# The first attention of a twelve-layer program rebuilt with transposed scores and two exponentials per wide key block

### Which function is being tuned?

```python
B, L, D, H = (32, 64, 512, 32)   # as drawn; here x has 1024 tokens in one batch
HD = D // H
q = (x @ Wq.T + bq).reshape(b, l, h, hd).transpose(0, 2, 1, 3)
k = (x @ Wk.T + bk).reshape(b, l, h, hd).transpose(0, 2, 1, 3)
v = (x @ Wv.T + bv).reshape(b, l, h, hd).transpose(0, 2, 1, 3)
scores = jnp.einsum('bhqd,bhkd->bhqk', q, k) / math.sqrt(hd)
scores = jnp.where(causal, scores, -jnp.inf)
att = jax.nn.softmax(scores, axis=-1)
out = jnp.einsum('bhqk,bhkd->bhqd', att, v)
out = out.transpose(0, 2, 1, 3).reshape(b, l, d)
return out @ Wo.T + bo            # added to x
```

### What was edited?

ATT1 gets code of its own on every engine and is no longer in groups and phases. Keys and queries are projected with the channels on partitions for all 1024 tokens, eight heads at a time. The high and low parts of each head are moved by DMAs into operand tiles: query rows hold high, low and high, key rows high, high and low, so that one matmul gives the full product. Each head's scores are made twice. First as before, rows of queries, through a ring of two PSUM banks, for the row maxima alone. The maxima are transposed, and a DMA writes them as two more rows of the query operand, against key rows of -1. Then the transposed scores less the maximum (keys on partitions, queries in columns) are made a block of 128 keys at a time into one of two slots of two banks each. ScalarE takes the exponential of a slot in float32. The high part of key blocks 0 to 3 (1024, 896, 768 and 640 columns) comes from a second exponential of the same slot, written as float32r; that of blocks 4 to 7 from a VectorE copy. GpSimd subtracts for the low part of blocks 0 to 5, VectorE of blocks 6 and 7. Two matmuls a block multiply both parts with a padded value tile that holds the values' high part, their low part and a column of ones for the sum, four blocks behind the scores. The results of three heads are copied out, transposed and divided by the sums. The output projection comes once, at the end.

In the cut diff a line such as `# GpSimd` says whose code follows.

```diff
+SET, VW = 3, 2 * HD1 + 1
+LAG = 4
+ACT_HI, POOL_LO = 4, 6
-GROUPS = {ATT1: 4, ATT3: 8}
+GROUPS = {ATT3: 8}
...
+def ring_at(n, j):
+    if n + 2 < H1:
+        for b in range(j // HT + 1):
+            yield "row", n + 2, j, b
+    if n == -2 and j < TT - 3:
+        yield "v", j + 3
+    if j == 2 and 0 <= n + 1 < H1:
+        yield "x", n + 1
+    if n >= 0 and n % 8 == 4 and n // 8 < 3 and j in PROJ_AT:
+        which, half = divmod(PROJ_AT.index(j), 2)
+        yield "proj", n // 8 + 1, which, half
+    if j == 6 and set_before(n) is not None:
+        for half in range(2):
+            yield "o", set_before(n), half
...
+            def att1_parts(c, h):
+                m = att[ATT1]
+                r, src = att1_row(h), slice(h % 8 * HD1, h % 8 * HD1 + HD1)
+                for which, half in ((0, 0), (0, 1), (1, 0), (1, 1)):
+                    ring_done(sp, ("proj", h // 8, which, half))
+                if h >= 4:
+                    sp.wait_ge(sem("a1_st"), TT * (h - 3))
+                q, done = m.q[h % 4], sem(f"a1_q{h % 4}")
+                for row, part in ((0, m.stage_hi), (HD1, m.stage_lo), (2 * HD1, m.stage_hi)):
+                    sp.dma_start(q[r + row:r + row + HD1, :].bitcast(F32), part[1][src, :].bitcast(F32)).then_inc(done, 16)
...
+ # GpSimd
+                def lo(s):
+                    h, j = divmod(s, TT)
+                    wait_hi(pool, s)
+                    w = att1_cols(j)
+                    pool.wait_ge(sem("a1_exp"), s + 1)
+                    nc.gpsimd.tensor_tensor(m.p_lo[j % 4][:, w], m.p[s % 3][:, w], m.p_hi[j % 4][:, w].bitcast(F32), ALU.subtract)\
+                        .then_inc(sem("a1_lo_pool"), 1)
...
+ # ScalarE
+                def exponent(s):
+                    j = s % TT
+                    if s >= 3:
+                        wait_lo(act, s - 3)
+                    act.wait_ge(sem("a1_st"), s + 1)
+                    src = W[:, 2 * (s % 2):2 * (s % 2) + 2, :].rearrange("p b c -> p (b c)")[:, j * P:T]
+                    nc.scalar.activation(m.p[s % 3][:, att1_cols(j)], src, ACT.Exp, scale=HD1 ** -0.5).then_inc(sem("a1_exp"), 1)
+                def hi(s):
+                    j = s % TT
+                    if s >= 4:
+                        act.wait_ge(sem("a1_pv"), s - 3)
+                    src = W[:, 2 * (s % 2):2 * (s % 2) + 2, :].rearrange("p b c -> p (b c)")[:, j * P:T]
+                    nc.scalar.activation(m.p_hi[j % 4][:, att1_cols(j)], src, ACT.Exp, scale=HD1 ** -0.5).then_inc(sem("a1_hi_act"), 1)
...
+                def x_row(h):
+                    key = ("x", h)
+                    if h >= 2:
+                        act.wait_ge(sem(f"a1_x{h % 2}"), 16 * (h // 2))
+                    ring_full(act, key)
+                    nc.scalar.activation(m.xrow[h % 2][:, :], ring_bank(key)[0:2 * TT, 0:P], ACT.Copy).then_inc(ring_freed(key), 1)
...
+ # VectorE
+                def maximum(h, i, b):
+                    key = ("row", h, i, b)
+                    n = min(D, (i + 1) * P - b * D)
+                    ring_full(dve, key)
+                    at = i if b == 0 else TT + i - HT
+                    to = m.mx[h % 2][:, at:at + 1]
+                    if b == i // HT:
+                        ins = nc.vector.tensor_tensor_reduce(ring_bank(key)[:, 0:n], ring_bank(key)[:, 0:n], m.row_mask[:, D - n:D], 1.0, NONE,
+                                                             ALU.add, ALU.max, to)
+                    else:
+                        ins = nc.vector.tensor_reduce(to, ring_bank(key)[:, 0:n], AX, ALU.max)
+                    ins.then_inc(ring_freed(key), 1)
+                def hi(s):
+                    j = s % TT
+                    if s >= 4:
+                        dve.wait_ge(sem("a1_pv"), s - 3)
+                    dve.wait_ge(sem("a1_exp"), s + 1)
+                    w = att1_cols(j)
+                    nc.vector.tensor_copy(m.p_hi[j % 4][:, w], m.p[s % 3][:, w]).then_inc(sem("a1_hi_dve"), 1)
+                def lo(s):
+                    j = s % TT
+                    wait_hi(dve, s)
+                    w = att1_cols(j)
+                    nc.vector.tensor_tensor(m.p_lo[j % 4][:, w], m.p[s % 3][:, w], m.p_hi[j % 4][:, w].bitcast(F32), ALU.subtract)\
+                        .then_inc(sem("a1_lo_dve"), 1)
...
+ # TensorE
+                def row(h, i, b):
+                    if i == 0:
+                        pe.wait_ge(sem(f"a1_q{h % 4}"), 48 + 64 * (h // 4))
+                        pe.wait_ge(sem(f"a1_k{h // 2 % 3}"), 96 * (h // 6 + 1))
+                    bank, full = ring(("row", h, i, b))
+                    lo, hi = b * D, min((i + 1) * P, (b + 1) * D)
+                    nc.tensor.matmul(bank[:, 0:hi - lo], m.q[h % 4][:, i * P:(i + 1) * P], m.k[h // 2 % 3][:, lo:hi], start=True, stop=True)                        .then_inc(full, 1)
...
+                def scores(s):
+                    h, j = divmod(s, TT)
+                    if s >= 2:
+                        pe.wait_ge(sem("a1_exp"), s - 1)
+                        if (s - 2) % TT < ACT_HI:
+                            wait_hi(pe, s - 2)
+                    if j == 0:
+                        pe.wait_ge(sem(f"a1_x{h % 2}"), 16 * (h // 2 + 1))
+                    first, key = 2 * (s % 2), m.k[h // 2 % 3][:, j * P:(j + 1) * P]
+                    for half in (1, 0) if j < HT else (1,):
+                        lo, hi = max(j * P, half * HALF), (half + 1) * HALF
+                        nc.tensor.matmul(W[:, first + half, lo - half * HALF:HALF], key, m.q[h % 4][:, lo:hi], start=True, stop=half != j // HT)
+                    diag = j % HT * P
+                    nc.tensor.matmul(W[:, first + j // HT, diag:diag + P], ident_r[:, :], m.mask_t_r[:, :], start=False, stop=True)                        .then_inc(sem("a1_st"), 1)
+                def values_of(s):
+                    h, j = divmod(s, TT)
+                    last = h % SET == SET - 1 or h == H1 - 1
+                    wait_hi(pe, s)
+                    wait_lo(pe, s)
+                    if j == 0:
+                        pe.wait_ge(sem("a1_pad_lo"), h + 1)
+                    for half in (0, 1) if j < HT else (1,):
+                        if j == 0 and h % SET == 0 and h:
+                            pe.wait_ge(sem("a1_ob"), 2 * (h // SET) - 1 + half)
+                        lo, hi = max(j * P, half * HALF), (half + 1) * HALF
+                        at = slice(lo - j * P, hi - j * P)
+                        out_ = Y[:, half, lo - half * HALF:HALF]
+                        nc.tensor.matmul(out_, m.pad[h % SET][:, j, :], m.p_hi[j % 4][:, at], start=j == 0 and h % SET == 0, stop=False)
+                        ins = nc.tensor.matmul(out_, m.pad[h % SET][:, j, :], m.p_lo[j % 4][:, at], start=False,
+                                               stop=last and j == HT * half + HT - 1)
+                    ins.then_inc(sem("a1_pv"), 1)
...
+                for n in range(-2, H1 + 1):
+                    for j in range(TT):
+                        s = TT * n + j
+                        if 0 <= n < H1:
+                            scores(s)
+                        for key in ring_at(n, j):
+                            if key[0] == "row":
+                                row(*key[1:])
+                            if key[0] == "v":
+                                values(key[1])
+                            if key[0] == "x":
+                                x_rows(key[1])
+                            if key[0] == "proj":
+                                project(*key[1:])
...
+                        if 0 <= s - LAG < TT * H1:
+                            values_of(s - LAG)
```

More of the change, by code:

```diff
@@ L127, in plan, with ring_order, set_before, set_heads @@
         c.early = EARLY.get(before.kind, 1) if before else 0
-        c.prepares = after is not None and c.kind not in GROUPS
+        c.prepares = after is not None and c.kind not in WHOLE
     return calls, chunks, xb
+def ring_order():
+    for half in range(2):
+        for which in range(2):
+            yield "proj", 0, which, half
+    for t in range(3):
+        yield "v", t
+    for n in range(-2, H1 + 1):
+        for j in range(TT):
+            yield from ring_at(n, j)
+def ring_at(n, j):
[10 more added lines that the diff above has]
+    if j == 6 and set_before(n) is not None:
+        for half in range(2):
+            yield "o", set_before(n), half
+def set_before(n):
+    if n == H1:
+        return (H1 - 1) // SET
+    return n // SET - 1 if n > 0 and n % SET == 0 else None
+def set_heads(n_set):
+    return min(SET, H1 - SET * n_set)
+PROJ_AT = (3, 4, 5, 7)
+ATT1_SPLIT = {0: 2, 1: 3, 14: 4, 22: 5}
+RING = {key: n for n, key in enumerate(ring_order())}
 class Chain:
@@ L313, in build @@
         m.v_lo = a("v_lo", [P, TT, P], F32R)
[L314 to L340, removed]
+        m.cos = a("cos", [P, TT, HD3 // 2])
+        m.sin = a("sin", [P, TT, HD3 // 2])
+        m.by_sin = a("by_sin", [P, 2 * (m.heads + 1), HD3 // 2])
```

(60 more changed lines are left out.)

546 lines of the change are left out of this document (376 added, 170 removed).

### What does the profiler show before the change?

One profiled execution on the slowest core, in us unless ns is written; L12 is line 12 of the kernel. 1 busy time (PEld: TensorE's weight loads), 2 busy tenths in 40 slices (PEclk: granted clock), 3 DMA queues, 4 the chain that ended last, 5 costly groups with the idle time before them and its releaser, 6 DMA issues. The chain is left out here.

```text
span 3516.9 us, 44922 instructions
## 1 busy us (share of the span) xinstructions
PE 3066.8 (87%) x15312; PEld 2484.3 (71%) x15312; DVE 1968.2 (56%) x3459; ACT 1434.8 (41%) x2968; POOL 949.9 (27%) x750
## 2 busy tenths in 40 slices
PE   7999999997989999998666667989888898989877
PEld 6787778776766767677455456777777777777765
DVE  3544334456666667576445536656556566656562
ACT  3333333333555656463223223434344444434341
POOL 4454445443111111113022032313222322313222
PEclk9999999998998989889778688999999999999998
DMA  3222222221000000002111121000000001000001
GB/s 114 84 98 90 90 90 94 85 93 48 10 11 1 20 1 10 1 1 75 49 45 36 40 69 51 19 19 19 19 19 19 23 15 37 15 23 19 19 25 51
DMA packets 30149, 144.91 MB, mean 41 GB/s; under 512 B 4176, under 2 KB 4560, under 8 KB 29920
## 3 DMA queue, kind: packets, MB, share of 16 engines
q1 hardware_dynamic: 29920, 141.95, 12.1%
HBM read 139.85 MB, written 2.10 MB: 40 GB/s over the span
## 5 line engine op out<-in xcount | busy, mean ns | idle before, releaser
L547 POOL TENSOR_TENSOR w_lo<-raw,w_hi 128x1024 fp32r<-128x1024 f32 (+1 forms) x292 | 579.1, 1995 | 794.8 <-ACT w_hi L693 623.2
L1363 DVE TENSOR_TENSOR a_pt_lo<-Y,a_pt_hi 128x512 fp32r<-128x512 f32 (+3 forms) x768 | 422.9, 555 | 175.2 <-ACT a_pt_hi L895 168.9
L895 ACT ACTIVATE a_pt_hi<-Y 128x512 fp32r<-128x512 f32 (+3 forms) x768 | 373.9, 491 | 323.3 <-PE Y L1854 315.2
L1344 DVE TENSOR_REDUCE a_nmax<-W 128x1 f32<-128x128 f32 (+7 forms) x512 | 383.3, 753 | 112.2 <-PE W L1835 108.4
L887 ACT ACTIVATE a_prob<-W,a_nmax 128x128 f32<-128x128 f32 (+7 forms) x512 | 378.6, 739 | 116.5 <-DVE a_nmax L1344 112.3
L1854 PE MATMUL Y<-ident,a_prob 128*128 128x128 f32 x2304 | 404.0, 287 | 7.8 <-DVE a_prob L1355 7.3
L693 ACT ACTIVATE w_hi<-raw 128x1024 fp32r<-128x1024 f32 (+1 forms) x260 | 214.8, 843 | 323.5 <-PE Y L350 125.8
L348 PE MATMUL W<-w_hi,xt_hi 128*128 128x512 f32 (+1 forms) x704 | 258.6, 367 | 62.0 <-issue 43.7
L1854 PEld LDWEIGHTS Y<-ident,a_prob 128*128 128x128 f32 x2304 | 276.5, 146 | 40.4 <-DVE a_prob L1355 8.4
L637 POOL TENSOR_TENSOR a_rot<-a_rot,a_by_sin 128x640 f32<-128x640 f32 x64 | 100.1, 1564 | 713.7 <-DVE a_by_sin L1325 713.7
L348 PE MATMUL W<-xt_hi,w_hi 128*128 128x512 f32 (+1 forms) x672 | 267.5, 398 | 18.4 <-issue 7.5
(11 more groups left out here) (291 smaller groups left out, 7103.5 us busy)
## 6 DMA issues: line engine op xcount, KB each, us to landing
raw<-in_weights SPq DMA_DIRECT2D x170, 768.0 KB, 4.2
x<-in_x SPq DMA_DIRECT2D x2, 1024.0 KB, 7.2
out<-x SPq DMA_DIRECT2D x1, 2048.0 KB, 7.4
f_bias<-in_ffn_b SPq DMA_DIRECT2D x6, 256.0 KB
a_bias_qkv<-in_att_qkv_b SPq DMA_DIRECT2D x1, 768.0 KB
f_own_block<-in_own_block SPq DMA_DIRECT2D x2, 256.0 KB
a_bias_o<-in_att_o_b SPq DMA_DIRECT2D x1, 256.0 KB
a_cos<-in_rope_cos SPq DMA_DIRECT2D x1, 256.0 KB
```

The lines of the kernel that those rows point to most:

```text
L547: nc.gpsimd.tensor_tensor(w_lo[to][:, lo:hi], raw[:, slot, lo:hi], w_hi[to][:, lo:hi].bitcast(F32), ALU.subtract).then_inc(sem(f"w_lo_{par ...
L895: nc.scalar.activation(m.pt_hi[s][:, ph.cols(j):HALF], Y[:, s, ph.cols(j):HALF], ACT.Copy).then_inc(ph.sem("pt_hi"), 1)
L1344: nc.vector.tensor_reduce(m.nmax[:, row % 8:row % 8 + 1], ph.scored(row, q), AX, ALU.max, negate=True).then_inc(ph.sem("nmax"), 1)
L1363: nc.vector.tensor_tensor(m.pt_lo[s][:, q], Y[:, s, q], m.pt_hi[s][:, q].bitcast(F32), ALU.subtract)\
```

### How long did it take before?

| what | value |
|---|---|
| time, median of 3 runs | 3509.15 us (3500.29 to 3520.61) |
| span of the profiled execution | 3516.9 us; its time is not listed apart from the three above |
| busy over the span | PE 3066.8 us (87%), PEld 2484.3 (71%), DVE 1968.2 (56%), ACT 1434.8 (41%), POOL 949.9 (27%) |
| mean granted TensorE clock | 0.920 of full speed |
| first projection result of ATT1 read by VectorE | 838.5 us |

### Did it help?

The kernel now needs 5.0% less time.

The changed kernel took 3332.52 us (median of 4 runs, 3329.46 to 3332.71), the kernel before 3506.15 us (median of 4, 3500.29 to 3520.61). The ratio is 0.950, 95% interval 0.9479 to 0.9522: 174 us faster.

The account below looks back on a forecast made before the run. TensorE was taken to bound the first attention; after the change, unevenly overlapping engines give 17 us a head, 545 us for 32 heads, plus 70 us, about 610 instead of 770 us. Predicted 3345 us, range 3265 to 3440.

Parts of the forecast that it names:

- The stage before goes by TensorE: First attention before the change, about 770 us long: TensorE sets the pace, busy 705 of 760 us.
- TensorE's time is its instruction count, at 193 ns each: First attention: TensorE costed by instruction count; dropping 1152 transposes and one product leaves about 2330 instead of 3650.
- TensorE's time after, 450 to 490 us: New first attention stage: about 2330 TensorE instructions at 193 to 210 ns make 450 to 490 us.
- The other engines' loads in a head: New stage, per head: ScalarE 10.7, VectorE 10 to 11, GpSimd 8.7 to 10 us, none above TensorE's 14.
- They don't overlap evenly, 17 us a head: New stage: wide blocks about 8 us (ScalarE), narrow about 9 (TensorE and VectorE alternating); 545 us for 32 heads.
- 70 us outside the heads: New stage: projections, first DMAs, values, the last heads' drain and the output projection take 70 us.
- The way to end slower: New stage's heads serialise and each takes over 22 us; at 24 us, near 3575 us; slower given 0.07.
- the two-bank ring: New stage's slower case: this ring, the two score slots and in-order queues serialise, over 22 us a head.

### Why was the prediction right, and which step of it was not?

The main cause of the 174 us is that the change makes the scores of the first attention from operand tiles of 128 rows, where the kernel before used 64 rows. The rows are the partitions over which a matmul sums. In a query tile 50 of the 128 rows hold data and the others zeros; a key tile holds the rows of two heads. With the score matmuls of the kernel before widened to 128 rows, and nothing else changed, it took 3407.5 us, 99 us less. With the changed kernel's scores narrowed to the 64 rows that hold data, it took 3684.2 us, 352 us more and 178 us more than before the change. The 64 rows cost in two ways. The larger one is there at an equal clock. The stage before consists of four groups of eight heads, each in a short first and a long second phase. In stretches of a second phase that ran at the upper clock level in both kernels, each block of 128 query rows took 0.41 us less with the wide score matmuls, and the 128-row mask matmul behind them 0.23 instead of 0.33 us; in the first phases a head took 4.29 instead of 5.45 us. Over the stage that makes, by an estimate from these numbers (51 us in the second phases, 37 in the first), about 88 of the 103 us by which the wide rows shortened it (767 to 665 us). The other way is the clock, with about 15 us: the granted clock of the first phases rose from 0.85 to 0.92 in the mean. In the changed kernel narrowed to 64 rows the clock counted for more: the mean over its heads was 0.55, while TensorE was 98% busy. Whether the time at an equal clock goes into the 64-row matmul itself or into the change between 64 and 128 rows was not tried apart.

The Trainium skill, in TensorEngine Tiling (Array Packing), section Tiling Modes, says "Mode switching requires drain": going from one row tiling to another empties TensorE. The 0.41 us a block at an equal clock, part of which falls on the 128-row mask matmul, agree with it. The Trainium skill, in TensorE: Matmul & The Clock Gate, Part 1, says that the gate sets the clock by how busy the array has been. By the profile's busy time that does not fit here: with the third product left out TensorE was busy for 54 us without a gap in a first phase, and stood at the lower level all the while, and in the changed kernel it stood at 1.00 in a head that was 84% busy (11.0 of 13.1 us). Widening the rows of the score matmuls, with that product left out in both, raised the clock of such a phase from 0.62 to 0.95 while the busy share went down, from 94 to 81%. So the measurement decides. A caution belongs to it: at the lower level the same matmuls last longer, so a high busy share is in part the result of the low clock.

Point by point:

- **The stage before goes by TensorE.** Right. With ScalarE's and VectorE's copies cut to 128 columns each, which took 81 and 98 us off these engines, the stage took 766 us as it did before (767).
- **TensorE's time is its instruction count, at 193 ns each, so the removed transposes and the third product are the gain.** This is the step that failed. The forecast time was spared by luck: it hung on the new stage, where no score matmul is narrow. The kernel before without the third product, 384 instructions fewer, took 3514.4 us, 0.25% longer; with 768 instructions fewer in place of the transposes it took 3538.3 us, 0.9% longer. The second phases did get shorter (one from 115 to 105 us without the product and to 108 us without the transposes), but the clock in the first phases fell from 0.85 to 0.62, and one went from 76 to 90 and 93 us. The 193 ns were a mean that held the extra time of the 64-row matmuls and the low clock. Behind wide rows the same product is worth 33 us: 3374.2 us without it, 3407.5 with it. So of the 174 us, 99 come from the rows alone, 33 more from the third product once the rows are wide, and the last 42 (3374.2 - 3332.5, from kernels timed beside different runs of before) from the rest of the rebuild, among it the transposes. That share was not taken apart, and the split depends on the order: with 64-row scores the rest of the rebuild did not gain anything but cost 178 us.
- **TensorE's time after, 450 to 490 us.** Right: 485 us for 2311 instructions, 210 ns each. The price a matmul fitted because the new stage has no 64-row matmuls: with its score matmuls over 64 rows it was 416 ns (735.6 us for 1768 in a stretch of 750 us). Nothing in the prediction said so.
- **The other engines' loads in a head: ScalarE 10.7, VectorE 10 to 11, GpSimd 8.7 to 10, TensorE 14 us.** Measured in a regular head, without projections or an output: ScalarE 8.2, VectorE 9.5, GpSimd 10.6, TensorE 11.0 us (15.1 with everything, 485 us over 32 heads). ScalarE's was too high: its twelve exponentials add up to 8.7 instead of 9.7 us, and in the wide blocks each begins before the one ahead of it has ended. That they come without a row sum may be why each is shorter, and was not tried. GpSimd's was too low: its six subtractions alone take 10.2 us (2.4 us for 1024 columns, but still 1.0 us for 384).
- **They don't overlap evenly, 17 us a head: about 8 us for the four wide blocks, held by ScalarE, and 9 for the four narrow ones, held by TensorE and VectorE over a ring of two banks.** Right in kind, a little long: 13.07 us for a regular head, 15.2 with an output, 28 to 32 with a projection, 15.9 in the mean. In a regular head the wide blocks took 6.5 us, with ScalarE at work nearly throughout, and the narrow ones 6.6. For the narrow ones the cause was another: there ScalarE waited 1.20, 1.04 and 1.44 us for GpSimd's subtractions. This is read from the waits. TensorE no longer sets a regular head: with 12 matmuls a head left out it took 12.9 us, and the kernel 3335.2 us against 3332.5.
- **70 us outside the heads.** Measured 84: 592 us of stage less 508 us from the first exponential (888.6) to the last results turned (1397). The head's 17 us were too long and the 70 us too short, so the two errors partly cancelled: forecast were 545 and 70 us, which make 615 and not the 610 of the prediction, and the stage came out at 592, against 767 before. So 3345 us was forecast and 3332.5 measured.
- **The way to end slower, heads of 24 us and 3575 us.** It did not come. Heads as long as that were seen once, 26.04 us with the changed kernel's scores over 64 rows, in a kernel of 3684 us, and there TensorE was busy 98% of the time at a clock of 0.55; it was not the two-bank ring.
- **The second exponential**, which the change is named for, is worth 46 us in its stage: with VectorE copying those high parts, the stage took 652 us instead of 606. The kernel as a whole took only 11 us more (3343.9 us), since the second attention ran 32 us shorter in that run, for a reason that was not found. The prediction counted the second exponential in ScalarE's load, but gave what it saves no term.

### What carries over to other kernels?

Look at the row count of every matmul in a TensorE-bound stage before counting instructions: here 384 of 3688 matmuls went over 64 rows among 128-row ones and cost 99 us, while leaving out the transposes that seemed to be the waste gained nothing while the scores stayed narrow. Rows of zeros can fill such an operand up without changing the result. Read the granted clock by stretch in both traces; when work is taken off TensorE and the total stays, see whether the busy time went up as the clock went down. A mean time per instruction carries whatever that stage suffers from, and holds only while the mix of shapes is kept.

### What did the runs show of the hardware?

- Changing 64 rows to 128 in both operands of the score matmuls, 384 of 3688, with the counts and columns of all instructions kept, brought the first attention's stretch from 767 to 665 us of the trace (granted clock 0.90 to 0.95).
- The granted clock, a mean over the two levels 1.2 GHz (0.5) and 2.4 GHz (1.0), did not follow TensorE's busy share: 0.62 at 94% busy with 64-row scores in a first phase (0.50 over 54 us without a gap in it), 0.95 at 81% in the same phase with 128-row scores, 0.55 at 98% in the changed kernel with 64-row scores, 1.00 at 84% with 128-row ones. With one of two products left out the changed kernel's stage was granted 0.87 instead of 0.94.
- Taking instructions away from TensorE did not make a kernel faster whose stage TensorE held: without 384 matmuls it was 0.25% slower, with 768 instructions fewer 0.9%.
- VectorE's copy of 512 columns between SBUF tiles beside a running GpSimd subtraction took 1074 ns in the mean in the changed kernel, while its copy of 384 columns took 573. With all high parts copied by VectorE, the copy of 1024 columns took 686 ns in the mean and that of 896 columns 2343 ns; in the head looked at GpSimd was idle during the first and subtracting during the second.
